# Moving q/k stores to ScalarE, shortening the loads of the input stage, and 52 rows a head, in two attention layers

## The edit

SyncE stores only the third piece of each pair and loads only group 0 in the stage of inputs; groups 1 and 2 are loaded at the start of the attention stage. ScalarE issues the five stores of the first two pieces, each behind the instruction that made it. Each head has 52 rows in DRAM and in the loads in place of 51 (the added row is 0 for q and -1 for k). In the second attention layer the third piece is made by GpSimd, not by VectorE. In the attention stage the maxima lead by 26 units, the turning of the maxima comes a step earlier, the reciprocals and the output projections three and four steps later, the four `den` moves of a group's half become one that goes first, and GpSimd normalises both halves behind both part_maxima.

```diff
--- before.py
+++ after.py
@@ -28,7 +28,8 @@
 VW = 32
 TERMS = ((0, 0), (0, 1), (1, 0), (1, 1), (0, 2), (2, 0))
 PIECES = 3
-ROWS_QK = len(TERMS) * DH + PIECES
+FIXED = PIECES + 1
+ROWS_QK = len(TERMS) * DH + FIXED
 PAIRS = 3
 ROTS = 3
 RESTS = 4
@@ -784,6 +785,13 @@
             (block, loaded, row_set, rows_stored, mixed, step, var_ready, std_ready, tile_ready, turned,
              y_copied, proj_done, rot_a, rot_used, summed, piece0, rest, piece1, piece2, v_done, v_used, cleared):
 
+        def store(eng, b, k, piece):
+            pair = 2 * b + k
+            for i, term in enumerate(TERMS):
+                if term[k] == piece:
+                    eng.dma_start(t["parts"][b, k, :, i * DH:(i + 1) * DH, :], a["pieces"][piece][:, pair % PAIRS, :])\
+                        .then_inc(t["pair_stored"][pair % PAIRS], 16)
+
         @block.sync
         def _(sp):
             sp.dma_start(t["cos"][:, :], a["cos_in"]).then_inc(loaded, 16)
@@ -793,20 +801,17 @@
                 for b in range(B):
                     for k in range(2):
                         sp.dma_start(t["parts"][b, k, :, len(TERMS) * DH:, :],
-                                     a["pieces"][k][0:HEADS, 0:1, :].to_broadcast([HEADS, PIECES, L]))\
+                                     a["pieces"][k][0:HEADS, 0:1, :].to_broadcast([HEADS, FIXED, L]))\
                             .then_inc(rows_stored, 16)
             for b in range(B):
                 for k in range(2):
                     pair = 2 * b + k
-                    for i, term in sorted(enumerate(TERMS), key=lambda e: e[1][k]):
-                        sp.wait_ge((piece0, piece1, piece2)[term[k]], NH * (pair + 1))
-                        sp.dma_start(t["parts"][b, k, :, i * DH:(i + 1) * DH, :],
-                                     a["pieces"][term[k]][:, pair % PAIRS, :]).then_inc(t["pair_stored"][pair % PAIRS], 16)
+                    sp.wait_ge(piece2, NH * (pair + 1))
+                    store(sp, b, k, 2)
                 if b == 1:
                     if layer == 0:
                         sp.wait_ge(cleared, 2)
-                    for g in range(3):
-                        load_group(sp, t, layer, a, g)
+                    load_group(sp, t, layer, a, 0)
 
         @block.tensor
         def _(pe):
@@ -850,6 +855,13 @@
                 project(b, (1,))
                 values(b)
 
+        def last_piece(eng, n):
+            b, k, h = jobs[n]
+            c, pair = slice(h * HALF, (h + 1) * HALF), 2 * b + k
+            eng.wait_ge(piece1, n + 1)
+            eng.tensor_tensor(a["pieces"][2][:, pair % PAIRS, c], a["rest"][:, n % RESTS, :],
+                              a["pieces"][1][:, pair % PAIRS, c], ALU.subtract).then_inc(piece2, 1)
+
         @block.vector
         def _(dve):
             link = chain(dve, step)
@@ -859,13 +871,6 @@
                     wait_for_fetch(dve, t, 0, b)
                     combine(dve, t, b, mixed, a["x"][b], a["x"][b], 2 * NT * b)
                 norm_steps(dve, t, link, (var_ready, std_ready, tile_ready), b, a["x"][b](), a["norm"][b]())
-
-            def last_piece(n):
-                b, k, h = jobs[n]
-                c, pair = slice(h * HALF, (h + 1) * HALF), 2 * b + k
-                dve.wait_ge(piece1, n + 1)
-                dve.tensor_tensor(a["pieces"][2][:, pair % PAIRS, c], a["rest"][:, n % RESTS, :],
-                                  a["pieces"][1][:, pair % PAIRS, c], ALU.subtract).then_inc(piece2, 1)
 
             def rotate(b):
                 for n in range(JB * b, JB * (b + 1)):
@@ -887,8 +892,8 @@
                         dve.wait_ge(rest, n - ROTS + 1)
                     dve.tensor_tensor(a["rot"][:, n % ROTS, :], a["ra"][:, n % 2, :], a["rb"][:, n % 2, :],
                                       ALU.add).then_inc(summed, 1)
-                    if n >= LATE:
-                        last_piece(n - LATE)
+                    if layer == 0 and n >= LATE:
+                        last_piece(dve, n - LATE)
                 bias = t["rows"][:, ROWS[f"att{layer}_bv"]:ROWS[f"att{layer}_bv"] + 1, :].to_broadcast([P, TPH, D])
                 for h in range(NH):
                     dve.wait_ge(v_done, NH * b + h + 1)
@@ -911,8 +916,9 @@
                 if b + 1 < B:
                     norm(b + 1)
                 rotate(b)
-            for n in range(len(jobs) - LATE, len(jobs)):
-                last_piece(n)
+            if layer == 0:
+                for n in range(len(jobs) - LATE, len(jobs)):
+                    last_piece(dve, n)
 
         @block.gpsimd
         def _(pool):
@@ -925,6 +931,8 @@
                         pool.wait_ge(piece2, n - RESTS + 1)
                     pool.tensor_tensor(a["rest"][:, n % RESTS, :], a["rot"][:, n % ROTS, :],
                                        a["pieces"][0][:, pair % PAIRS, c], ALU.subtract).then_inc(rest, 1)
+                    if layer and n >= LATE:
+                        last_piece(pool, n - LATE)
 
             if layer == 0:
                 for b in range(2):
@@ -934,6 +942,9 @@
                     pool.wait_ge(mixed, 2 * NT * (b + 1))
                     fetch(pool, t, b + 2)
                 take_rest(b)
+            if layer:
+                for n in range(len(jobs) - LATE, len(jobs)):
+                    last_piece(pool, n)
 
         @block.scalar
         def _(act):
@@ -954,12 +965,18 @@
                 if pair >= PAIRS:
                     wait_for_pair(act, t, layer, pair - PAIRS)
                 act.activation(a["pieces"][0][:, pair % PAIRS, c], a["rot"][:, n % ROTS, :], ACT.Copy).then_inc(piece0, 1)
+                if h == NH - 1:
+                    act.wait_ge(piece0, n + 1)
+                    store(act, b, k, 0)
 
             def second_piece(n):
                 b, k, h = jobs[n]
                 c, pair = slice(h * HALF, (h + 1) * HALF), 2 * b + k
                 act.wait_ge(rest, n + 1)
                 act.activation(a["pieces"][1][:, pair % PAIRS, c], a["rest"][:, n % RESTS, :], ACT.Copy).then_inc(piece1, 1)
+                if h == NH - 1:
+                    act.wait_ge(piece1, n + 1)
+                    store(act, b, k, 1)
 
             copy_turned(0)
             for b in range(B):
@@ -981,16 +998,17 @@
 M_BANK, NM = 3, 2
 O_BANK = 7
 STEPS = NH * NT
-LEAD = 24
+LEAD = 26
 QUARTER = HALF // 2
 UH = UN // NH
 WARM = 8
 GROUPS = B * NG
+MOVES = GH + 1
 
 
 def fill_plan():
 
-    plan = [[] for _ in range(GROUPS * STEPS + 12)]
+    plan = [[] for _ in range(GROUPS * STEPS + 16)]
     first = [("max", *divmod(u, UN), k) for u in range(LEAD) for k in range(2)]
     first.insert(2 * UH + 4, ("turn_max", 0, 0, 0))
     for u in range(LEAD, GROUPS * UN):
@@ -999,11 +1017,11 @@
     for g in range(GROUPS):
         for h in range(NH):
             if g or h:
-                plan[STEPS * g + NT * h - 3].append(("turn_max", g, h, 0))
+                plan[STEPS * g + NT * h - 4].append(("turn_max", g, h, 0))
         for h in range(NH):
             if g % NG == NG - 1:
-                plan[STEPS * g + NT * (h + 1) + 4].append(("recip", g // NG, h, 0))
-                plan[STEPS * g + NT * (h + 1) + 10].append(("project", g // NG, h, 0))
+                plan[STEPS * g + NT * (h + 1) + 7].append(("recip", g // NG, h, 0))
+                plan[STEPS * g + NT * (h + 1) + 14].append(("project", g // NG, h, 0))
     return first, plan
 
 
@@ -1050,7 +1068,7 @@
 
             def normalise(b, h):
                 c = slice(h * HALF, (h + 1) * HALF)
-                pool.wait_ge(moved[h], 16 * 2 * GH * NG * (b + 1))
+                pool.wait_ge(moved[h], 16 * MOVES * NG * (b + 1))
                 pool.wait_ge(spread[h], 16 * (b + 1))
                 if b:
                     pool.wait_ge(filled, number["project", b - 1, h, 0] + 1)
@@ -1060,7 +1078,8 @@
                 for h in range(NH):
                     if g < GROUPS:
                         part_maxima(g, h)
-                    if g and g % NG == 0:
+                if g and g % NG == 0:
+                    for h in range(NH):
                         normalise(g // NG - 1, h)
 
         @block.sync
@@ -1078,12 +1097,13 @@
                 sp.wait_ge(out_copied, NH * g + h + 1)
                 if b and g0 == 0:
                     sp.wait_ge(normed, NH * (b - 1) + h + 1)
+                c = slice(h * HALF, (h + 1) * HALF)
+                r = slice(DH * GH * g0, DH * GH * (g0 + 1))
+                sp.dma_start(a["den"][r, h, :], a["o_raw"][DH:P:GR, h, :].rearrange("j (a c) -> j a c", a=DH))\
+                    .then_inc(moved[h], 16)
                 for j in range(GH):
                     r = DH * (GH * g0 + j)
-                    sp.dma_start(a["num"][r:r + DH, h * HALF:(h + 1) * HALF],
-                                 a["o_raw"][GR * j:GR * j + DH, h, :]).then_inc(moved[h], 16)
-                    sp.dma_start(a["den"][r:r + DH, h, :], a["o_raw"][GR * j + DH:GR * j + DH + 1, h, :]
```

(8 more changed lines are left out.)

## The program it belongs to

```python
q = _rope(proj(Wq, bq)); k = _rope(proj(Wk, bk)); v = proj(Wv, bv)
scores = einsum('bhtd,bhsd->bhts', q, k) / sqrt(8)
attn = softmax(scores, axis=-1)
out = einsum('bhts,bhsd->bhtd', attn, v)      # then heads are joined
x = x + out @ Wo + bo
```

## Baseline

| what | before |
|---|---|
| median of 3 runs | 2661.12 us (2655.6 to 2663.99) |
| the profiled execution's own time | 2663.2 us |
| its span in the trace | 2661.4 us |
| TensorE busy | 2045.4 us (77%) |
| VectorE busy | 2008.1 us (75%) |
| ScalarE busy | 1503.5 us (56%) |
| GpSimd busy | 547.9 us (21%) |
| mean granted TensorE clock, of full speed | 0.868 |

### Its profile

One profiled execution on the slowest core, in us unless ns is written; L12 is line 12 of the kernel. 1 busy time (PEld: TensorE's weight loads), 2 busy tenths in 40 slices (PEclk: granted clock), 3 DMA queues, 4 the chain that ended last, 5 costly groups with the idle time before them and its releaser, 6 DMA issues. The chain is left out here.

```text
span 2661.4 us, 46242 instructions
## 1 busy us (share of the span) xinstructions
PE 2045.4 (77%) x16904; PEld 964.4 (36%) x16904; DVE 2008.1 (75%) x3432; ACT 1503.5 (56%) x2914; POOL 547.9 (21%) x676
## 2 busy tenths in 40 slices
PE   6889873892439999999999539999999999259920
PEld 5668662772212222222222312222222222259920
DVE  6676766664758999999995758999999995475636
ACT  3434431241115988989899216988989888105510
POOL 2233220475620000000000120000000000006655
PEclk9899885796767999999999768999999999559965
DMA  4000000134340001010000340101100100302211
GB/s 182 1 0 0 0 14 25 46 97 78 114 144 15 25 29 35 26 33 31 29 17 10 105 144 16 31 23 35 31 27 31 32 14 10 108 8 69 68 49 55
DMA packets 93241, 120.14 MB, mean 45 GB/s; under 512 B 22896, under 2 KB 55792, under 8 KB 92784
## 3 DMA queue, kind: packets, MB, share of 16 engines
q1 hardware_dynamic: 84080, 99.11, 11.7%
q0 software_dynamic: 8960, 18.37, 2.9%
HBM read 69.18 MB, written 42.73 MB: 42 GB/s over the span
## 5 line engine op out<-in xcount | busy, mean ns | idle before, releaser
L1252 DVE TENSOR_REDUCE mx<-psum 128x1 f32<-128x1024 f32 x1024 | 1175.2, 1216 | 88.6 <-PE psum L1140 88.6
L1229 ACT ACTIVATE p<-psum 128x512 f32<-128x512 f32 x2048 | 1102.5, 596 | 125.9 <-PE psum L1162 91.3
L1140 PE MATMUL psum<-ks,qs 64*128 64x512 bf16 x2048 | 636.6, 394 | 103.8 <-PEq L84 70.5
L1174 PE MATMUL psum<-p,v_ext 128*32 128x256 f32 x8192 | 657.9, 393 | 42.1 <-ACT p L1229 42.1
L1162 PE MATMUL psum<-qs,ks 64*128 64x512 bf16 x2048 | 631.3, 384 | 1.7 <-ACT p L1229 1.3
L1174 PEld LDWEIGHTS psum<-p,v_ext 128*32 128x32 f32 x8192 | 162.2, 108 | 478.4 <-ACT p L1229 257.3
L1162 PEld LDWEIGHTS psum<-qs,ks 64*128 64x128 bf16 x2048 | 122.8, 94 | 405.7 <-ACT p L1229 369.4
L1046 POOL CAST m_near<-mx 128x16 bf16<-128x16 f32 x128 | 25.1, 196 | 1043.3 <-DVE mx L1252 1039.2
L604 ACT ACTIVATE hid<-psum,stage 128x128 f32<-128x128 f32 x448 | 132.5, 367 | 180.5 <-PE psum L574 180.5
L548 POOL DMA_INDIRECT x_in<-n_rows,token_of x152 | 168.3, 1107 | 249.2 <-POOLq L84 183.3
L1140 PEld LDWEIGHTS psum<-ks,qs 64*128 64x128 bf16 x2048 | 118.6, 94 | 161.6 <-DVE mx L1252 81.0
(11 more groups left out here) (192 smaller groups left out, 2097.7 us busy)
## 6 DMA issues: line engine op xcount, KB each, us to landing
qs<-qk_parts SPq DMA_DIRECT2D x128, 102.0 KB
ks<-qk_parts SPq DMA_DIRECT2D x128, 102.0 KB
qk_parts<-piece__1 SPq DMA_DIRECT2D x48, 256.0 KB, 3.7
qk_parts<-piece__2 SPq DMA_DIRECT2D x48, 256.0 KB, 3.4
answers<-y_out SPq DMA_DIRECT2D x152, 64.0 KB, 1.6
ew<-in_moe SPq DMA_DIRECT2D x1, 5136.0 KB, 18.1
ew<-in_moe SPq DMA_DIRECT2D x1, 4624.0 KB, 14.7
n_rows<-xn SPq DMA_DIRECT2D x8, 512.0 KB, 3.2
```

The source lines that it names most:

```text
L1140: pe.matmul(psum[:, bank, :], a["qs"][r, g % NKF, j % KM, i * P:(i + 1) * P], a["ks"][r, g % NKF, j % KM, k * HALF:(k + 1) * HALF], start= ...
L1174: last = pe.matmul(psum[GR * j:GR * j + VW, O_BANK, q], t["v_ext"][:, b * NT + i, VE * (h0 + j):VE * (h0 + j) + VW], a["p"][:, (GH * s + j ...
L1229: act.activation(a["p"][:, n % NP, :], psum[:, S_BANK + n % NS, :], ACT.Exp, scale=DH ** -0.5)\
L1252: dve.tensor_reduce(a["mx"][:, g % 2, h, j, 0, c:c + 1], psum[:, bank:bank + 2, :].rearrange("p a c -> p (a c)"), AX.X, ALU.max)\
```

## Expected

VectorE was taken to pace the stage of inputs until its last pair of pieces, where all engines wait for stores behind 24 loads. It summed 2661 - 52 - 7 - 6 + 3 to about 2593 us, range 2574 to 2616 in 8 of 10 cases.

## Timing with the edit

Run time went down by 2.4%.

The changed kernel took 2597.98 us (median of 8 runs, 2595.59 to 2600.48), the kernel before 2662.32 us (median of 8 runs, 2655.6 to 2667.8). The ratio is 0.9759, with a 95% interval of 0.9748 to 0.977: 64 us, or 2.4%, faster. The profiled execution took 2599.07 us, its span 2596.9 us.

A forecast was written before the change was run, and what follows sets the result against it.

The forecast's parts named there:

- a DMA share of 0.20: Idle windows of both layers' stages of inputs: about three of 16 engines; 52 rows may spread wider, counted as nothing.
- The wait, 52 us for both layers: Last pair of pieces, stage of inputs: the 28.11 us wait for a store should vanish, some 26 us a layer.
- not behind: Stage of inputs, after the change: five of six stores are not behind the 8 loads left on SyncE at all.
- the longer lead: Maxima in the attention stage: leading by more units is work moved, not removed, counted as zero.
- The third piece taken off VectorE, 7 us of 11.4: Second layer's stage of inputs: VectorE loses 11.4 us, GpSimd grows to about 38 us; 7 us gain counted.
- ScalarE's stores, 3 us in all: Stage of inputs: ScalarE issues 40 stores a layer, with a wait for its own piece; 3 us lost in all.
- The forecast's danger: ScalarE held about 1 us by each of 80 stores: up to 80 us lost, about 2676 us; slower given 0.03.
- The attentions, 6 us: Ends of batches lose 3 to 4 us; later reciprocals and projections and one `den` move return 6 us in all.

## Afterwards

### Why the prediction was right

The forecast was 2593 us; the kernel took 2598 us, 64 us less than before. The main cause is the one that it named: in each layer's stage of inputs, 24 loads stood on SyncE ahead of the stores of the third batch, and the ring of three pairs, and with it every engine, waited 28 us for those stores. Why the loads were slow the forecast saw, a DMA share of 0.20, three of 16 engines, but counted nothing for, and it is worth most of the gain by itself: with 51 rows a head a load left SyncE every 1.2 to 1.9 us once eight were out, with 52 rows every 0.41 us at a share of 0.81. With that one row added, and nothing else changed, the kernel took 2609.2 us against 2658.8, 50 us where the whole change gave 64; 39.5 us of it lay in the stages of inputs. For 16 us of the wait the DMA engines moved 75 GB/s at the share of 0.20; in its last 10 us they moved 341 GB/s at 0.99, the stores that had piled up.

One slip lies in the sum itself: 2661 - 52 - 7 - 6 + 3 is 2599, not the 2593 that was forecast. The terms as written thus came within 1 us of the time, but by luck, as two of them were wrong in size and nearly cancelled.

The Trainium skill, "DMA: Bandwidth & Descriptors", section "Why a DMA increments its semaphore by 16 and not by 1", states the rule: a transfer is spread over the largest number of engines up to 16 that divides the slowest dimension (of those longer than 1) of both sides. By that rule 51 rows give 3 engines and 52 rows give 13, and the trace agrees: the shares were 0.20 and 0.81 (3/16 is 0.19, 13/16 is 0.81).

- *The wait, 52 us for both layers: right in cause and in place.* It is gone whole in the changed kernel. Either of two edits would have done most of it: 8 loads in place of 24 ahead of the stores, alone, left waits of 5.6 and 5.9 us and took 2623.8 us; 52 rows alone left 8.2 and 8.7 us, the time of the stores. That the five stores issued by ScalarE are "not behind" the loads was no part of the cause: with that edit alone the wait grew to 31 us and the kernel to 2678.0 us, since the ring needs all six stores.
- *The net of the stages of inputs: too large.* The terms for the wait, for VectorE's lighter load and for ScalarE's issuing came to 52 + 7 - 3 = 56 us; the stages, measured to the first exponential of each attention, became 44.3 us shorter. Of the 11.7 us between, 4.7 us are the longer lead, which the forecast put at zero: two more reductions of maxima stand ahead of the first exponential, and with the attention stage's edits alone it came 2.2 and 2.5 us later in its layer. The next two points are 3.1 and 3.8 us, which together make up the difference.
- *The third piece taken off VectorE, 7 us of 11.4: mis-sized.* With it put back on VectorE the stage was 3.9 us longer. Of the 10.9 us removed, 5.9 us came back in the rotation's sums, which wait for GpSimd where the two run side by side. And the last third piece, made by GpSimd, ended 7.2 us behind the last rotation; made by VectorE, 4.9 us.
- *ScalarE's stores, 3 us in all: mis-sized, though the total hardly shows it.* In the first layer the last rotation began 23.7 us behind the last copy of `y_b`, against 21.3 us before and again with the stores put back on SyncE. In the second layer, with VectorE still making the third piece, it began 73.2 us behind the stage's table load, against 68.8 us before. That is 6.8 us, 3.8 more than counted. In the changed kernel with only the stores put back on SyncE the stages became just 1.8 us shorter together: where GpSimd makes the third piece the last rotation came 1.1 us earlier, and a wait of 2.84 us for a store came back. The total, a ratio of 0.9738 against 0.9759, cannot be told from the changed kernel's. The forecast's danger, a microsecond of ScalarE for each store, came near in size (1.8 to 2.7 us for three).
- *The attentions, 6 us: the term that failed in size.* They and their ends gave 20.6 us. With the attention stage's edits alone, 14 us were gained. A half group is the time from one of ScalarE's copies of the sums to the next; the six at the ends of batches inside the attentions took 130.5 us together before and 116.7 after. Each had cost more than VectorE's wait of about 1.1 us for `den`: 1.4 to 1.7 us in four of them (20.9 to 21.2 us against 19.49 elsewhere), and 3.0 and 4.4 us in the two where the granted clock fell too. And 52 rows alone gave 10.5 us there: no wait for `den` was left inside the attentions, and these half groups took 19.9 us. The slow loads, issued just ahead of the moves of `den`, had held these up: by the semaphore records of the traces, at the first end of a batch, the moves had all landed 5.4 us after the last was issued, 1.4 us behind the last load; with 52 rows the loads had landed before, and it took 1.0 us. The two edits overlap, so their shares do not add up, and which of the attention stage's edits counted was not separated.

So the stage of inputs was overrated by 12 us and the attention underrated by 15.

### What to carry to other kernels

When a wait for a store is long, look at what stands ahead of it on the issuing engine, and at the DMA share while it waits: a share that sits still at 0.20, as here, points to three engines of 16, and a padded row may be worth as much as a reordering. Moving issues to another engine frees nothing while one member of the set that is waited for stays behind the slow ones. An elementwise instruction moved from VectorE to GpSimd is not free for VectorE; compare the mean time of the untouched instructions beside it. And a store issued by a computing engine delays what that engine makes next, so look at the pace of the engine behind it and not only at the total.

### What the runs showed of the hardware that was not expected

The lengths of VectorE's slowed rotations follow GpSimd's. In the changed kernel, second layer (start, us):

```profile
1485.88 1.27 DVE L893 TENSOR_TENSOR rot<-ra,rb 128x512 f32<-128x512 f32 x1
```

```profile
1485.45 1.15 POOL L932 TENSOR_TENSOR rest<-rot,piece__2 128x512 f32<-128x512 f32 x1
1486.56 1.61 POOL L862 TENSOR_TENSOR piece__2<-rest,piece__2 128x512 bf16<-128x512 f32 x1
```

The rotation began while GpSimd's subtraction ran, which ended at 1486.60, and it ended 0.55 us behind that, at 1487.15; GpSimd's next one, begun at 1486.56, then took 1.61 us in place of 1.15, its length where no rotation runs. A rotation alone takes 0.69 us. The products ahead of the rotation, with one input in PSUM, kept their 0.74 us. The Trainium skill, "SBUF — State Buffer", section "Who interferes with whom", says that a VectorE instruction with both inputs in SBUF and a GpSimd instruction that reads SBUF exclude each other, the later waiting for the earlier to end; the trace agrees.

The granted clock can fall at an end of batch, though no engine waits long there: in the kernel before, two of the six such half groups took 23.93 and 22.50 us in windows of 20 us with a mean granted clock of 0.83 and 0.91, the other four 20.9 to 21.2 us at 1.00. With 52 rows alone the six took 19.9 us each, and with the attention stage's edits alone 19.4 us. In the three kernels that had both the slow loads and the old moves of `den` the half group was over 22 us at 9 of 18 such ends, in the five others at none of 30. So it went with VectorE's wait for `den`; why it came at some of these ends and not at others stays open.
